# LSTM loop: semaphore waits and decrements moved behind TensorE's placed matmuls, and the weight copy moved to GpSimd's second turn position

**Profiler page.** One profiled execution on the slowest core, in us unless ns is written; L12 is line 12 of the kernel. 1 busy time (PEld: TensorE's weight loads), 2 busy tenths in 40 slices (PEclk: granted clock), 3 DMA queues, 4 the chain that ended last, 5 costly groups with the idle time before them and its releaser, 6 DMA issues. The chain is left out here.

```text
span 13920.1 us, 1985787 instructions
## 1 busy us (share of the span) xinstructions
PE 12267.7 (88%) x912840; PEld 11191.8 (80%) x912840; DVE 6508.6 (47%) x47006; ACT 7235.8 (52%) x43647; POOL 3927.4 (28%) x8378
## 2 busy tenths in 40 slices
PE   2897979794999999999999999999999999999997
PEld 2686868683888888888888888888888888888886
DVE  4868686865333333333333333333333333333335
ACT  2676767673444444444444444444444444444443
POOL 5777778772111111111111111111111111111110
PEclk7999989997999999999999999999999999999998
DMA  4666666662000000000000000000000000000000
GB/s 98 181 165 181 168 176 169 172 164 66 0 0 0 0 0 0 0 0 0 0 0 0 0 0 0 0 0 0 0 0 0 0 0 0 0 0 0 0 0 19
DMA packets 338811, 541.96 MB, mean 39 GB/s; under 512 B 184679, under 2 KB 261001, under 8 KB 326412
## 3 DMA queue, kind: packets, MB, share of 16 engines
q1 hardware_dynamic: 102880, 292.25, 7.2%
q0 software_dynamic: 221600, 223.50, 6.9%
q10 hardware_dynamic: 14182, 24.55, 0.6%
HBM read 286.01 MB, written 252.14 MB: 39 GB/s over the span
## 5 line engine op out<-in xcount | busy, mean ns | idle before, releaser
L1498 PE MATMUL p_g<-ring,wh 128*32 128x16 f32 x800000 | 8173.9, 185 | 777.6 <-DVE ring L1619 732.0
L1498 PEld LDWEIGHTS p_g<-ring,wh 128*32 128x32 f32 x800000 | 7572.4, 109 | 1282.9 <-DVE ring L1619 1133.3
L1612 DVE CUSTOM_DVE_ANT_1 cj<-cell 128x4 f32<-128x4 f32 x12500 | 2035.9, 163 | 5811.3 <-ACT cell L1544 5795.2
L1544 ACT ACTIVATE cell<-p_g 128x3 f32<-128x3 f32 x12500 | 2174.4, 174 | 4748.6 <-PE p_g L1498 4748.6
L436 POOL DMA_INDIRECT eb<-node_tab,eidx x1650 | 2189.0, 1327 | 622.0 <-issue 456.4
L1468 PE MATMUL p_g<-xq,idn 128*32 128x24 f32 (+3 forms) x80032 | 1880.8, 190 | 60.0 <-PEq L1485 9.0
L1667 POOL COPY wc<-wi 128x256 f32<-128x256 f32 x1250 | 495.8, 397 | 4009.4 <-POOLq L1663 4009.4
L1468 PEld LDWEIGHTS p_g<-xq,idn 128*32 128x32 f32 x80032 | 1410.1, 109 | 231.8 <-issue 10.8
L1654 POOL COPY held<-ring 128x6 f32 x2501 | 471.5, 189 | 2819.0 <-POOLq L1653 2819.0
L1619 DVE SCALAR_TENSOR_TENSOR ring<-og,p_g 128x1 f32<-128x1 f32 x6250 | 969.8, 155 | 627.5
L1548 ACT ACTIVATE tc<-cell 128x1 f32<-128x1 f32 x6250 | 1216.1, 195 | 0.1
(11 more groups left out here) (245 smaller groups left out, 8529.5 us busy)
## 6 DMA issues: line engine op xcount, KB each, us to landing
edge_tab<-eb SPq DMA_DIRECT2D x96, 1133.1 KB
edge_tab<-eb SPq DMA_DIRECT2D x96, 793.2 KB
eb<-node_tab,eidx POOLq DMA_INDIRECT x1650
q_tab<-x SPq DMA_DIRECT2D x100, 250.0 KB, 4.0
edge_tab<-eb SPq DMA_DIRECT2D x96, 131.5 KB
x<-q_tab ACTq DMA_DIRECT2D x48, 250.0 KB, 8.2
qt<-q_tab ACTq DMA_DIRECT2D x44, 250.0 KB
edge_tab<-eb SPq DMA_DIRECT2D x96, 92.1 KB
```

The source lines that it names most:

```text
L1498: m = pe.matmul(to[32 * q:32 * q + 32], wh[:, k, D * q + 32 * c:D * q + 32 * c + 32], ring[:, (s - 1) % TS, k:k + 1].broadcast_to([128, w] ...
L1544: act.activation(cell[:, s, k, 0:6:2], gate_at(h, u, k)[:, :, 0], ACT.Tanh).then_inc(l_s[k], 1)
L1612: dve.tensor_tensor_reduce(cj[:, k, :].rearrange("p (a b) -> p a b", a=2), cell[:, s, k, 0:4].rearrange("p (a b) -> p a b", a=2), cell[:, ...
```

**Timings so far.**

| what | us |
|---|---|
| time, median of 3 runs | 13919.54 (13916.25 to 13924.86) |
| the profiled execution's own time | 13921.94 |
| its span | 13920.1 |
| PE busy | 12267.7 (88%) |
| DVE busy | 6508.6 (47%) |
| ACT busy | 7235.8 (52%) |
| POOL busy | 3927.4 (28%) |
| gate matmuls, 800000 of them | 8173.9 |
| ACT copy of the projected piece, 1250 of them | 441.3 |
| POOL copy of the weights, 1250 of them | 495.8 |

**Task.**

```python
x_proj = jnp.einsum('btd,gd->btg', x, W_ih) + b_ih + b_hh
...
def step(carry, xp):
    h, c = carry
    gates = xp + h @ W_hh.T
    i, f, g, o = jnp.split(gates, 4, axis=-1)
    c = jax.nn.sigmoid(f) * c + jax.nn.sigmoid(i) * jnp.tanh(g)
    h = jax.nn.sigmoid(o) * jnp.tanh(c)
    return ((h, c), h)
_, hs = jax.lax.scan(step, (h0, c0), jnp.swapaxes(x_proj, 0, 1))
```

**Modification.** On TensorE the wait and decrement for the copied weights (`l_w`) move from the head of `project` in the fourth step to the end of the third step's placing. The two decrements of `l_h` in the second and fourth step move from ahead of the placed matmuls to behind them. The signal `l_wf` on the fourth gate matmul of each turn goes away. On GpSimd the copy of the weights no longer waits for that signal: it follows `keep(1)`, which waits for `l_hist`, and the two `feed` copies follow it in exchanged order. The copy of `zc`, once in ten turns, moves to the first turn of a block.

```diff
--- before.py
+++ after.py
@@ -1409,7 +1409,7 @@
                 wh = sb(sub, "wh", [128, KC, G4])
                 xq = [sb(sub, f"xq{h}", [128, HB[h], GT]) for h in range(2)]
                 wc, zc = sb(sub, "wc", [128, KC * 128]), sb(sub, "zc", [128, KC, PT])
-                l_w, l_pd, l_wf = sem("l_w"), sem("l_pd"), sem("l_wf")
+                l_w, l_pd = sem("l_w"), sem("l_pd")
                 ring = sb(sub, "ring", [128, TS, KC])
                 cell = sb(sub, "cell", [128, TS, KC, 6])
                 og, tc = sb(sub, "og", [128, 2]), sb(sub, "tc", [128, 2])
@@ -1471,8 +1471,6 @@
                         return m
 
                     def project():
-                        pe.wait_ge(l_w, 1)
-                        pe.sem_inc(l_w, -1)
                         for k in range(KC):
                             for q in range(4):
                                 m = pe.matmul(p_g[0][2][32 * q:32 * q + 32, 384:384 + PT], wc[:, k * 128 + 32 * q:k * 128 + 32 * q + 32], zc[:, k, :],
@@ -1502,8 +1500,6 @@
                             pe.wait_ge(l_h[g][0], v)
                             for c in (0, 1, 2, 3):
                                 m = gate(c, 0)
-                                if s == 0 and c == 0:
-                                    m.then_inc(l_wf, 1)
                             pe.wait_ge(l_h[g][1], v)
                             for c in (0, 1, 2):
                                 m = gate(c, 1)
@@ -1521,14 +1517,17 @@
                                 pe.sem_inc(l_x[1 - h], -1)
                                 place_x(1 - h, 0)
                                 place_x(1 - h, 1).then_inc(l_hist, 1)
+                                if h == 1:
+                                    pe.wait_ge(l_w, 1)
+                                    pe.sem_inc(l_w, -1)
                             elif u == 1:
-                                for k in range(KC):
-                                    pe.sem_inc(l_h[1 - g][k], -HG[1 - g])
                                 place_x(1 - h, 2)
                                 if h == 0:
                                     place_x(1 - h, 3).then_inc(l_xf[1 - h], 1)
                                 else:
                                     project()
+                                for k in range(KC):
+                                    pe.sem_inc(l_h[1 - g][k], -HG[1 - g])
                             else:
                                 place_x(1 - h, 3).then_inc(l_xf[1 - h], 1)
 
@@ -1659,38 +1658,35 @@
                         pool.tensor_copy(xq[h][:], xp[:, par, ds(t0 + HB[0] * h, HB[h]), 0:GT]).then_inc(l_x[h], 1)
 
                     def piece(g, t0=None):
-                        pool.wait_ge(l_wf, 1)
-                        pool.sem_inc(l_wf, -1)
                         if t0 is not None:
                             pool.tensor_copy(zc[:], hist[:, :, ds(t0, PT)])
                             g = 0
                         m = pool.tensor_copy(wc[:], wi[:, ds(g, 1), :].rearrange("p a c -> p (a c)"))
                         m.then_inc(l_w, 1)
 
-                    def turn_of(par, i, g, last=False, final=False):
+                    def turn_of(par, i, g, t0=None, last=False, final=False):
                         keep(1, i * TS)
-                        feed(0, (1 - par) if last else par, 0 if last else (g + 1) * TS)
+                        piece(g, t0)
+                        ahead, at = (1 - par, 0) if last else (par, (g + 1) * TS)
                         if not final:
-                            feed(1, (1 - par) if last else par, 0 if last else (g + 1) * TS)
+                            feed(1, ahead, at)
+                        feed(0, ahead, at)
                         keep(0, i * TS + HB[1])
 
-                    def block_of(par, i0, t0):
-                        with pool.Fori(0, PG - 1) as g:
+                    def block_of(par, i0, t0, final=False):
+                        turn_of(par, i0, 0, t0=t0)
+                        with pool.Fori(1, PG - 1) as g:
                             turn_of(par, i0 + g, g)
-                            piece(g + 1)
-                        turn_of(par, i0 + (PG - 1), None, last=True, final=(t0 is None))
-                        if t0 is not None:
-                            piece(0, t0)
+                        turn_of(par, i0 + (PG - 1), PG - 1, last=True, final=final)
 
                     for h in range(2):
                         pool.tensor_copy(xq[h][:], xp[:, 0, HB[0] * h:HB[0] * h + HB[h], 0:GT]).then_inc(l_x[h], 1)
-                    piece(0, PT)
                     with pool.Fori(0, NP // 2 - 1) as pair:
                         for par in range(2):
-                            block_of(par, pair * (2 * PG) + par * PG, pair * (2 * PT) + (par + 2) * PT)
-                    block_of(0, (NP - 3) * PG, (NP - 1) * PT)
-                    block_of(1, (NP - 2) * PG, 0)
-                    block_of(0, (NP - 1) * PG, None)
+                            block_of(par, pair * (2 * PG) + par * PG, pair * (2 * PT) + (par + 1) * PT)
+                    block_of(0, (NP - 3) * PG, (NP - 2) * PT)
+                    block_of(1, (NP - 2) * PG, (NP - 1) * PT)
+                    block_of(0, (NP - 1) * PG, 0, final=True)
                     for h in range(2):
                         pool.wait_ge(l_xf[h], 1)
                         pool.sem_inc(l_xf[h], -1)
```

**Effect.** Change in run time: -0.6%.

| | before | after |
|---|---|---|
| time, median of 4 runs each, us | 13921.58 (13916.25 to 13924.86) | 13836.87 (13831.35 to 13844.30) |
| ratio of the times | | 0.994, 95% interval 0.9923 to 0.9957 |
| span of the profiled execution, us | 13920.1 | 13834.8 |
| from the first step's to the last step's first half of the hidden state, us | 10421.1 | 10341.6 |
| ahead of that, us | 3382.2 | 3376.4 |

The account below looks back on a forecast made before the run. The LSTM loop's chain of 1250 five-step turns was taken to bound the kernel; 37.5 us from the fifth step plus 12 us from the first, about 50 us, gave 13870 us, 8 in 10 between 13832 and 13922.

Parts of the forecast that it names:

- The two long steps: LSTM loop: the fourth step's matmuls take 1.65 us to the next, the fifth and next turn's first 1.68 us each.
- The fifth step: End of each turn: ScalarE's copy of the projected piece delays the gates' tanh; moving it earlier gives 0.03 us a turn, 37.5 us.
- The first step: Start of each turn: 0.03 us excess may be the dropped signal or the loop's own jump; a third counted, 12 us.
- the loop's jump: First step of each turn: possible other source, beside the dropped signal, of its 0.03 us excess.
- The earlier projection: TensorE before the fifth step: with decrements and wait moved, the projection starts about 0.2 us earlier, and ScalarE's copy with it.
- The prediction's way to a slower kernel: Decrements hold the fifth step's first matmul some 0.05 us a turn, 62 us, near 13945 us; slower given 0.08.
- GpSimd's copy in its new place: Weight copy moves to a free place; slowing VectorE's next operation would be another way to a slower kernel.

**Why the prediction was right in its range and partly wrong in its causes.**

**The main cause.** A signal on a matmul that others follow without a pause stops TensorE's stream for about 26 ns, 32 matmul records later (a step has 128 records in the trace, two for each matmul of the program). Before the change two such stops lay on the chain in every turn of five steps, beside the one that every step has from its first gate signal: one from the signal to GpSimd on the first step's fourth matmul, one from the projection's signal to ScalarE, behind which the fifth step's matmuls began after 6 ns. The change drops the first signal and starts the projection 0.28 us earlier, so that a pause of 0.27 us follows the second signal, and the fifth step shows no stop from it. With the first signal put back into the kernel after (and a decrement on ScalarE that clears it), the first step went from a median of 1.653 to 1.678 us and the loop grew by 34.4 us, 31 us of it these 25 ns a turn. With the projection's signal taken out of the kernel before (and ScalarE's copy, cut to 2 of its 50 columns, put behind the first gates), the fifth step went from a median of 1.678 to 1.653 us and the time fell by 36.7 us, of which these 25 ns are again 31 us. By the Trainium skill, page "TensorE: Matmul & The Clock Gate", section "The cost: per-tile semaphore tail", increments on matmuls serialize and add 26.3 ns each to the tail behind a group of tiles. The trace agrees in size: the weight loads of a stop start 17, 14 and 17 ns apart where their neighbours have 5, 12 and 5 ns, 26 ns more.

**The two long steps.** The prediction read from the starts of the gate matmuls that only the fifth and the first step of a turn are too long, by 0.03 us each. That was right: their means were 1.690 and 1.683 us, against 1.652 us of the others, and all of the loop's gain came from them.

**The fifth step: size nearly right, cause wrong.** The prediction said that ScalarE's copy holds the gates, since the tanh starts at 8013.38 "straight behind it, with no wait for TensorE", and gave 37.5 us. The step gave 46 us, but not for that reason: that the size came near was luck, as the earlier projection moved the copy and the signal alike. With the copy cut from 50 columns to 2, so that it ended 0.09 us earlier, and all else as before, the step stayed at 1.690 us and the time at 13923.47 us. The trace had an answer to it: the tanh starts 252 ns behind the start of the 56th matmul record in the fifth step of before as in every other step, so it was TensorE that came late. That ScalarE showed no idle time was a coincidence of two ends. The 37 ns of the step are 25 ns of the signal's stop, and 12 ns that the mean lay over the median, mostly from 290 of 1250 turns in which the projection started 45 ns later still and the step took 45 ns more. After the change no turn has that.

**The first step: a term too small.** The prediction put the first step's excess down to the dropped signal or the loop's jump and counted 12 us. The step gave 34 us. The signal's stop is 25 ns of it in every turn, 31 us; the other 3 us lay in the first turn of each ten, and no run separates their cause. The jump is still there and the step takes 1.655 us.

**The earlier projection.** The prediction gave it 0.2 us from the moved wait and decrements. It came 0.28 us earlier (from 1.679 to 1.401 us behind the third step's new hidden state, medians). Either move alone was enough: with the decrements put back the kernel took 13838.69 us, with the wait put back 13837.49 us, and the change 13836.87 us.

**What did not happen.** The prediction's way to a slower kernel was that the decrements behind the projection hold the fifth step's first matmul. They do not: it starts 213 ns behind the new hidden state, as in the other steps, even where the projection started 0.06 us later than after the change. GpSimd's copy in its new place slowed no VectorE operation either; the second step stayed at 1.652 to 1.653 us.

**The sum.** Forecast were 50 us, measured 84.7 us, inside the range that was given. The difference is, in round numbers, 22 us of the first step's term (34 - 12), 9 us of the fifth's (46 - 37.5), and the 5.8 us ahead of the loop, which no part of the change explains and which are less than that part varies between traces (3369.8 to 3384.2 us). That makes 37 us where 35 us are missing; the first two turns, which the step means leave out, and the step from two single executions to the medians take the rest back.

**What to carry to other kernels.**

In a chain whose links are streams of small matmuls, a signal is no free thing: place it so that a pause of the stream comes before the 32nd record behind it. Moving the signal from the 8th to the 120th of 128 records took its price from 25 ns a step to nothing in the median; a pause of 0.37 us followed 24 records behind it. And an engine that shows no idle time ahead of an instruction need not be what holds it: compare the distance to the signal that it waits for with that in an undisturbed step, before counting on it.

**What the hardware showed that had not been expected.**

The stop does not come at the signal, but 32 records behind it: ahead of the 40th for a signal on the 8th, the 88th for the 56th, the 128th for the 96th. A pause of 6 ns ahead of the next matmuls left it in the chain; behind one of 95 ns it was not seen. By the Trainium skill, "TensorE: Matmul & The Clock Gate", section "Architectural detail: the array is 16× 32×32, not 1× 128×128", TensorE's queue holds 64 instructions; as an estimate from that page, 32 pairs of weight load and matmul fill it, which would fit the distance, but no run here shows what the queue did.

Every step carries the same stop from its first gate signal, ahead of the 88th record and so ahead of the 96th, which releases the second gates. Whether the chain would gain from another place for that signal was not tried.

TensorE's two decrements in a row start 156 ns apart, though each is shown as 51 ns long. The 45 ns that the wait ahead of the projection took longer in 290 turns of the kernel before did not come back where that wait was put at the same place with the projection earlier; what made them was not found.
